# A mixer's output product from f32 to f32r in three parts, with both operands split into high and low

## The edit

The product of the gated rows with the output weights was one f32 matmul for each 128 rows; it is now three f32r matmuls (high rows with high weights, high with low, low with high). ScalarE makes the high part of `yg` with a copy, and GpSimd the low part with a subtraction, tile by tile. `yg` has one buffer instead of two, and its two parts have two each. During attention GpSimd splits the normed output weights too, and four tensors of a tile instead of three are written to HBM. The stream's `cv`, `thx` and `thg` move to memory that was there before under other names.

```diff
@@ -115,7 +115,7 @@
     tok = sb("tok", [P, TOP1, NT], I32)
     xs = [nc.dram_tensor(f"sorted_rows{l}", (q * P, ROW), FP32).ap() for l, q in enumerate((Q0, Q1))]
     wi_split = nc.dram_tensor("in_weights_split", (FT, P, 2, 2 * D), FP32).ap()
-    wo_kept = nc.dram_tensor("out_weights_normed", (FT, P, D), FP32).ap()
+    wo_kept = nc.dram_tensor("out_weights_split", (FT, P, 2, D), FP32).ap()
     sums_kept = nc.dram_tensor("running_sums", (GROUPS * FT, 2 * SEQ), FP32).ap()
     chosen = [nc.dram_tensor(f"chosen_rows{l}", (TOP1 * TOKENS + SPARE * P, D), FP32).ap() for l in range(2)]
     top = sb("top", [P, NT, 8])
@@ -444,12 +444,14 @@
     w_raw = sb("w_raw", [P, 3 * D], where=atn)
     w_hi = sb("w_hi", [P, 2 * D], F32R, where=atn)
     w_lo = sb("w_lo", [P, 2 * D], F32R, where=atn)
-    w_out = sb("w_out", [P, D], where=atn)
+    w_out = w_raw[:, 2 * D:3 * D]
+    w_out_hi = sb("w_out_hi", [P, D], F32R, where=atn)
+    w_out_lo = sb("w_out_lo", [P, D], F32R, where=atn)
     atn.close()
     s_wraw, s_wkept = sem("mixer_weights_in"), sem("mixer_weights_kept")
     s_whi, s_wlo, s_nw = sem("mixer_weights_high"), sem("mixer_weights_low"), sem("norm_weights_in")
     s_blanked = sem("blank_made")
-    PER_GROUP, WKEPT = FT // GROUPS, 3
+    PER_GROUP, WKEPT = FT // GROUPS, 4
     s_atn = sem("attention_in")
     s_blank = [sem(f"scratch_blank{l}") for l in range(2)]
     BLANK = 16 * SPARE
@@ -504,7 +506,8 @@
                 load(f + 1)
             for n, part in enumerate((w_hi, w_lo)):
                 e.dma_start(wi_split[f, :, n, :], part[:, :].bitcast(FP32)).then_inc(s_wkept, 16)
-            e.dma_start(wo_kept[f, :, :], w_out[:, :]).then_inc(s_wkept, 16)
+            for n, part in enumerate((w_out_hi, w_out_lo)):
+                e.dma_start(wo_kept[f, :, n, :], part[:, :].bitcast(FP32)).then_inc(s_wkept, 16)
             if f == PER_GROUP - 1:
                 blank_rows(0, Q0)
             if f == 2 * PER_GROUP - 1:
@@ -805,11 +808,15 @@
                 e.wait_ge(s_wraw, 32 * (f + 1))
                 if f:
                     e.wait_ge(s_wkept, 16 * WKEPT * f)
-                e.tensor_copy(w_hi[:, :], w_raw[:, 0:2 * D]).then_inc(s_whi, 1)
-                e.tensor_scalar(w_out[:, :], w_raw[:, 2 * D:3 * D], nw[:, f:f + 1], None, ALU.mult)
-                e.wait_ge(s_whi, f + 1)
-                e.tensor_tensor(w_lo[:, :], w_raw[:, 0:2 * D], w_hi[:, :].bitcast(FP32),
-                                ALU.subtract).then_inc(s_wlo, 1)
+                e.tensor_scalar(w_out, w_out, nw[:, f:f + 1], None, ALU.mult).then_inc(s_whi, 1)
+                e.tensor_copy(w_hi[:, :], w_raw[:, 0:2 * D])
+                e.wait_ge(s_whi, 3 * f + 1)
+                e.tensor_copy(w_out_hi[:, :], w_out).then_inc(s_whi, 1)
+                e.drain().then_inc(s_whi, 1)
+                e.wait_ge(s_whi, 3 * f + 3)
+                e.tensor_tensor(w_out_lo[:, :], w_out, w_out_hi[:, :].bitcast(FP32), ALU.subtract)
+                e.tensor_tensor(w_lo[:, :], w_raw[:, 0:2 * D], w_hi[:, :].bitcast(FP32), ALU.subtract)
+                e.drain().then_inc(s_wlo, 1)
             for _ in range(ATTN_MEETS - NORM_MEETS - TAIL_MEETS - 1):
                 g.together()
             g.together()
@@ -1292,7 +1299,7 @@
     e_tok = sb("e_tok", [P, NC - 1, 2, NB], where=mix)
     e_in = sb("e_in", [P, 2, NB, NC - 1], where=mix)
     wi = sb("wi", [P, U, 2, 2 * D], where=mix)
-    wo = sb("wo", [P, 2, D], where=mix)
+    wo = sb("wo", [P, 2, 2, D], where=mix)
 
     wb = sb("wb", [P, 4, D], where=start)
     wb_hi = sb("wb_hi", [P, 4, D], F32R, where=start)
@@ -1310,8 +1317,8 @@
     keep = sb("keep", [P, SEQ], BF16, where=start)
     start.close()
 
-    cv = sb("cv", [P, 2, SEQ], where=stream)
-    thx, thg = sb("thx", [P, SEQ], where=stream), sb("thg", [P, SEQ], where=stream)
+    cv = h32
+    thx, thg = [xn[:, 2 * n:2 * n + 2, :].rearrange("p i d -> p (i d)") for n in range(2)]
     xc = sb("xc", [P, U, SEQ], where=stream)
     sgt = sb("sgt", [P, U, SEQ], where=stream)
     l_mat = sb("l_mat", [P, U, 2, SEQ], where=stream)
@@ -1320,7 +1327,9 @@
     st = sb("st", [P, 2, NC - 1, P], where=stream)
     y_off = sb("y_off", [P, NC - 1, P], where=stream)
     yd = sb("yd", [P, SEQ], where=stream)
-    yg = sb("yg", [P, 2, SEQ], where=stream)
+    yg = sb("yg", [P, SEQ], where=stream)
+    yg_hi = sb("yg_hi", [P, 2, SEQ], F32R, where=stream)
+    yg_lo = sb("yg_lo", [P, 2, SEQ], F32R, where=stream)
     sq = sb("sq", [P, SEQ], where=stream)
     warm = sb("warm", [P, 1], where=stream)
     m_mat = outs[:, :, :].rearrange("p (s h) t -> p s h t", s=2)
@@ -1646,6 +1655,7 @@
          "x", "z", "sum_diffs", "conv_first", "taps", "tanh_x", "tanh_z", "x_conv", "silu_z", "decay_mat", "m_mat",
          "x_turned", "x_dt", "x_decayed", "state_sums", "states", "y_off", "y_off_scaled", "y", "y_skip", "y_gated",
          "squares", "squares_summed", "out")]
+    s_yhi, s_ylo = sem("mix_y_high"), sem("mix_y_low")
     s_ones, s_evac, s_zeroed, t_var, t_root, s_tailed = [sem("mix_" + n) for n in (
         "squares_total", "out_kept", "squares_zeroed", "tail_variance", "tail_root", "tail_done")]
     PSZ, PSX, PO, PT, PY = bank[2], (bank[3], bank[4]), bank[5], bank[6], bank[7]
@@ -1723,8 +1733,8 @@
             w = tiles[4]
             if w.live:
                 e.wait_ge(s_o, done(w.g - 2))
-                e.dma_start(wo[:, w.two, :], wo_kept[bass.ds(w.f, 1), :, :]
-                            .rearrange("o p n -> p (o n)")).then_inc(s_wo[w.two], 16)
+                e.dma_start(wo[:, w.two, :, :], wo_kept[bass.ds(w.f, 1), :, :, :]
+                            .rearrange("o p a n -> p (o a) n")).then_inc(s_wo[w.two], 16)
 
         mixer_stream(Engine(e, "sync", None), step, lambda en, b: None)
 
@@ -1789,11 +1799,13 @@
             mm.then_inc(s_off, 1)
         w = tiles[4]
         if w.live:
-            e.wait_ge(s_yg, done(w.g))
+            e.wait_ge(s_ylo, done(w.g))
             e.wait_ge(s_wo[w.two], w.loaded_o)
+            hi, lo = [wo[:, w.two, part, :].bitcast(F32R) for part in range(2)]
             for i in range(TT):
-                mm = e.matmul(token_major((bank[0], bank[1]), i), yg[:, w.two, i * P:(i + 1) * P], wo[:, w.two, :],
-                              start=False, stop=w.end, skip_group_check=True)
+                for n, (l, r) in enumerate(((yg_hi, hi), (yg_hi, lo), (yg_lo, hi))):
+                    mm = e.matmul(token_major((bank[0], bank[1]), i), l[:, w.two, i * P:(i + 1) * P], r,
+                                  start=False, stop=w.end and n == 2, skip_group_check=True)
             mm.then_inc(s_o, 1)
 
     def mixer_pe_between(t, b):
@@ -1842,8 +1854,10 @@
         w = tiles[4]
         if w.live:
             e.wait_ge(s_yg, done(w.g))
+            e.wait_ge(s_o, done(w.g - 2))
+            e.activation(yg_hi[:, w.two, :], yg[:, :], ACT.Copy).then_inc(s_yhi, 1)
             e.wait_ge(s_acc, done(w.g - 1))
-            e.activation(sq[:, :], yg[:, w.two, :], ACT.Square).then_inc(s_sq, 1)
+            e.activation(sq[:, :], yg[:, :], ACT.Square).then_inc(s_sq, 1)
         w = tiles[0]
         if w.live:
             e.wait_ge(s_tap, done(w.g, 3))
@@ -1958,6 +1972,9 @@
                             ALU.mult).then_inc(s_xdec, 1)
         w = tiles[4]
         if w.live:
+            e.wait_ge(s_yhi, done(w.g))
+            e.tensor_tensor(yg_lo[:, w.two, :], yg[:, :], yg_hi[:, w.two, :].bitcast(FP32),
+                            ALU.subtract).then_inc(s_ylo, 1)
             e.wait_ge(s_sq, done(w.g))
             e.wait_ge(s_acc, done(w.g - 1))
             e.tensor_tensor(sq_sum[:, w.b % 2, :], sq_sum[:, w.b % 2, :], sq[:, :], ALU.add).then_inc(s_acc, 1)
@@ -1965,9 +1982,9 @@
         if w.live:
             e.wait_ge(s_yd, done(w.g))
             e.wait_ge(s_sg, done(w.g))
-            e.wait_ge(s_sq, done(w.g - 2))
-            e.wait_ge(s_o, done(w.g - 2))
-            e.tensor_tensor(yg[:, w.two, :], yd[:, :], sgt[:, w.four, :], ALU.mult).then_inc(s_yg, 1)
+            e.wait_ge(s_sq, done(w.g - 1))
+            e.wait_ge(s_ylo, done(w.g - 1))
+            e.tensor_tensor(yg[:, :], yd[:, :], sgt[:, w.four, :], ALU.mult).then_inc(s_yg, 1)
 
     def mixer_pool_between(q, b):
         e = q.e
@@ -1986,7 +2003,7 @@
         t.together()
 
     def mixer_act(a):
-        for s in (s_cv, s_thx, s_thz, s_diff, s_l, s_sq, s_offs):
+        for s in (s_cv, s_thx, s_thz, s_diff, s_l, s_sq, s_offs, s_yhi):
             a.e.drain().then_inc(s, BACK)
         start_act(a.e)
         a.together()
@@ -2003,7 +2020,7 @@
         v.together()
 
     def mixer_pool(q):
-        for s in (s_xdec, s_yg, s_acc):
+        for s in (s_xdec, s_yg, s_ylo, s_acc):
             q.e.drain().then_inc(s, BACK)
         start_pool(q.e)
         q.e.memset(sq_sum[:, 0, :], 0.0).then_inc(s_zeroed, 1)
```

## The computation

```python
y = (Y_diag + Y_off).reshape(b, s, H_, P_) + D_res
y = y.reshape(b, s, INTER)                       # INTER = 4096
yg = y * jax.nn.silu(gate)
var = jnp.mean(yg * yg, axis=-1, keepdims=True)
yn = norm_w * (yg * jax.lax.rsqrt(var + EPS))
return yn @ out_proj_w.T                         # 4096 -> 256
```

## The kernel as it stood

| what | value |
| --- | --- |
| median of 3 executions | 2514.99 us (2511.31 to 2516.11) |
| the profiled execution: time, span | 2512.04 us, 2510.2 us |
| busy over the span: PE, DVE, ACT, POOL | 78%, 67%, 58%, 36% |
| busy in the stream from 1400 to 1900 us: PE, DVE, ACT, POOL | 488.31, 432.90, 415.77, 235.19 us |
| granted TensorE clock from 1400 to 1900 us | 0.98 |
| one step: from one `cv` on ACT to the next (starts at 1600.68 and 1608.73) | 8.05 us |
| chain that ended last: PE, DVE, ACT | 56%, 13%, 10% of the span |

### Its profile

How to read it: one execution, slowest core, us unless ns; L and a number is a source line. 1 busy time by engine, 2 the same in 40 slices (tenths; PEclk the granted TensorE clock), 3 DMA queues, 4 the chain that set the end, 5 groups by cost and what they waited for, 6 DMA issues and landing times.

```text
span 2510.2 us, 45756 instructions
## 1 busy us (share of the span) xinstructions
PE 1960.5 (78%) x12107; PEld 1604.7 (64%) x12107; DVE 1673.6 (67%) x3630; ACT 1452.5 (58%) x3953; POOL 901.4 (36%) x832
## 2 busy tenths in 40 slices
PE   4786868687469256999999999999999976049990
PEld 4565656566357245888878887888788864037770
DVE  5666756566324567888888888888888867023445
ACT  1563717364124155888878887888888851025550
POOL 0110203021343110444444444444444434755550
PEclk8897968798589677999999999999999988579995
DMA  3160573022333402444434443444344434234557
GB/s 121 51 184 18 185 200 117 18 84 87 156 100 108 137 5 85 140 150 147 147 124 147 150 149 124 143 150 150 126 143 148 150 98 129 101 114 146 155 156 247
DMA packets 168211, 319.51 MB, mean 127 GB/s; under 512 B 20176, under 2 KB 110288, under 8 KB 165776
## 3 DMA queue, kind: packets, MB, share of 16 engines
q1 hardware_dynamic: 153584, 278.31, 34.8%
q0 software_dynamic: 14496, 39.73, 4.4%
HBM read 231.68 MB, written 86.29 MB: 127 GB/s over the span
## 4 chain that ended last, share of the span: by engine, by line
PE 56%; DVE 13%; ACT 10%; issue 8%; POOL 5%; DMA 4%; PEldq 1%; DVEq 1%; ACTq 1%; PEld 1%; SPq 1%; POOLq 0%
PE bank L1741 13%; PE bank L1795 7%; PE bank L1014 5%; PE bank L1769 5%; POOL sorted_rows L1127 5%; ACT work L669 4%; PE bank L1043 3%; PE bank L1788 3%; PE bank L1781 3%; PE bank L1755 3%; DVE nmax L589 2%; PE bank L1764 2%; PE bank L998 1%; PE bank L741 1%; PEldq L142 1%
## 5 line engine op out<-in xcount | busy, mean ns | idle before, releaser
L1741 PE MATMUL bank<-h_hi,wi 128*128 128x512 f32 x1024 | 402.5, 434 | 1.0 <-ACTq L142 1.0
L1903 DVE SCALAR_TENSOR_TENSOR cv<-bank,cw,cv 128x511 f32<-128x511 f32 (+2 forms) x384 | 287.5, 749 | 84.7 <-ACT cv L1836 49.7
L1830 ACT ACTIVATE l_mat<-l_mat,cum_tok 128x128 f32<-128x128 f32 x1024 | 315.7, 429 | 0.0
L1222 DVE SCALAR_TENSOR_TENSOR experts_sg<-experts_th,bank 128x96 f32<-128x96 f32 (+2 forms) x190 | 53.8, 283 | 331.0 <-ACT experts_th L1092 330.9
L1955 POOL TENSOR_TENSOR xdec<-xdt,dec_tok 128x384 f32<-128x384 f32 x128 | 107.8, 842 | 463.7 <-DVE xdt L1893 463.7
L1970 POOL TENSOR_TENSOR yg<-yd,sgt 128x512 f32<-128x512 f32 x128 | 228.1, 1782 | 77.4 <-DVE yd L1910 77.4
L1795 PE MATMUL bank<-wo,yg 128*128 128x256 f32 x1024 | 242.4, 380 | 0.3 <-POOL yg L1970 0.3
L1131 POOL DMA_INDIRECT chosen_rows<-experts_yo,experts_xt x174 | 167.7, 964 | 191.4 <-ACT experts_yo L1099 187.5
L1741 PEld LDWEIGHTS bank<-h_hi,wi 128*128 128x128 f32 x1024 | 194.5, 190 | 62.4 <-issue 24.4
L1741 PE MATMUL bank<-h_lo,wi 128*128 128x512 f32 x512 | 202.6, 396 | 0.0
L1795 PEld LDWEIGHTS bank<-wo,yg 128*128 128x128 f32 x1024 | 184.8, 190 | 20.6 <-POOL yg L1970 0.7
(11 more groups left out here) (293 smaller groups left out, 4888.1 us busy)
## 6 DMA issues: line engine op xcount, KB each, us to landing
wi<-in_weights_split SPq DMA_DIRECT2D x128, 512.0 KB, 3.5
l_mat<-running_sums SPq DMA_DIRECT2D x128, 512.0 KB, 4.5
experts_xt<-sorted_rows SPq DMA_DIRECT2D x174, 129.0 KB, 2.1
experts_got<-chosen_rows SPq DMA_DIRECT2D x32, 512.0 KB, 8.0
wo<-out_weights_normed SPq DMA_DIRECT2D x128, 128.0 KB, 2.0
sorted_rows<-blank SPq DMA_DIRECT2D x5, 2709.0 KB, 26.6
w_raw<-in_wi SPq DMA_DIRECT2D x32, 256.0 KB, 2.6
in_weights_split<-w_hi SPq DMA_DIRECT2D x32, 256.0 KB, 2.8
```

Source lines behind the costliest of these rows:

```text
L1741: mm = e.matmul(dst[:, :], l, r[:, k, tok], start=(n == 0), stop=(n == 3 * KD - 1))
L1830: last = e.activation(part, part, ACT.Relu, bias=cum_tok[:, c, hh, bass.ds(w.g, 1)], scale=-1.0)
L1903: e.scalar_tensor_tensor(out=cv[:, w.two, n:SEQ], in0=PSX[w.two][:, 0:SEQ - n], scalar=cw[:, bass.ds(w.f, 1), TAPS - 1 - n], in1=cv[:, w.t ...
```

## A guess before measuring

It took a ScalarE-VectorE ring of 8.05 us per step as the bound, with TensorE's saving and the added work absorbed in waits and only the last tile's chain growing near 2 us: 2516 us, between 2500 and 2530.

## On the chip

New time over old: 1.0058, so slower.

The kernel after takes 2529.56 us (median) against 2513.44 us for the kernel before on the same chip: 1.0058 times as long, with a 95% interval of 1.0038 to 1.0078. That is 14.6 us more (0.0058 times 2513.44). The profiled execution took 2529.56 us, with a span of 2527.7 us.

A forecast was written before the change was run, and what follows sets the result against it.

The forecast's parts named there:

- no change: Whole kernel: time stays at 2516 us, between 2500 and 2530; chance 0.53 for within 0.2%.
- The faster product shortens nothing, because ScalarE and VectorE form a ring that sets the step: Mixer's stream: cv, taps, thx to next cv close in 8.05 us; product's 0.35 us saving only lengthens TensorE's wait.
- The copy fits into ScalarE's wait for the taps: Mixer's stream: ScalarE's added copy, about 0.63 us, lands between exp and thx, inside the 1.26 us wait.
- The subtract ends 3.7 us after `cv` starts, and the product waits about 0.2 us: Mixer's stream: GpSimd's added subtract takes 1.28 us; the shorter product repays its wait of about 0.2 us.
- The way to slower that the prediction named: Stream: subtract beyond 1.8 us, late product and transposes, 0.1 to 0.2 us per step, about 2535 us; slower had 0.26.
- GpSimd has room for it: Mixer's stream: GpSimd can take the added subtract of 1.28 us.
- The weights' split in attention is off the path: Attention: the split adds about 1 us per tile, in time that GpSimd spends waiting.
- Only the last tile's chain grows, by about 2 us: End of the mixer's stream: last tile's chain grows by 0.63 + 1.28 + 0.3 - 0.35, near 2 us.

## Review

### Why the prediction was right about TensorE and wrong about no change

The prediction was 2516 us, within 2500 to 2530 us, with no change as the likeliest case. The measured 2529.56 us lie 0.44 us inside the upper edge of that range, and the kernel is clearly slower, by 0.58% (0.38% to 0.78%). What cost the time is no term of the prediction's sum, so that it lies in the range by luck. The main cause is on GpSimd: the added subtract delays its summing of the squares until VectorE's `xc` (the instruction that makes `xc` from `thx` and `cv`), and `xc`, which starts second, is held up. One extra GpSimd subtract put into the kernel before, with nothing else of the change, cost 0.59% (0.38% to 0.80%); the kernel after without its subtract was within 0.19% (0.03% to 0.36%) of the kernel before.

- **"The faster product shortens nothing, because ScalarE and VectorE form a ring that sets the step" (`cv` on ScalarE, three taps on VectorE, `thx` and the rest on ScalarE up to the next `cv`): right.** TensorE's part of a step became shorter by about 0.3 us: from the end of the state products to the start of the last matmul of the next projection it took 2.73 us before (1604.60 to 1607.33) and 2.44 us after (1606.29 to 1608.73). Its wait ahead of the transposes rose from 0.43 to 0.72 us and more. With half of the product left out of the kernel before, 0.86 us per step, the time was 0.9998 times as long (0.9985 to 1.0011). A TensorE that is 98% busy in the stream, 488.31 us of the 500 us from 1400 to 1900 us, was still not the limit; the idle weight load ahead of the transposes gave it away.
- **"The copy fits into ScalarE's wait for the taps": right.** It took 0.65 us, and the wait for the taps fell from 1.26 to 0.84 us but stayed.
- **"The subtract ends 3.7 us after `cv` starts, and the product waits about 0.2 us": right but for the wait.** The subtract took 1.28 us and ended 3.61 us after (1601.83 to 1605.44); the product began at 1606.05 us with no wait for it. Nor does the 0.2 us follow from the prediction's own figures, in which the product began only 3.76 us after `cv`. The way to slower that the prediction named, a subtract stretched beyond 1.8 us that makes the product late, did not happen.
- **"GpSimd has room for it": the step that failed.** There was room in GpSimd's sum of busy time, 235 of 500 us, but not at that place in the step. The summing of the squares used to run from 1603.10 us for 1.27 us, during the taps; it now starts when the subtract ends, at 1605.40 us, and is still running when `xc` starts at 1606.12 us. `xc` lost 0.44 us of the 0.57 us for which they overlap. Over the whole stream `xc` rose from a median of 692 ns to 1213 ns.
- **Why 0.5 us per step became only 8.1 us in the stream (first to last `thx`, 1046.2 to 1054.3 us):** VectorE's wait for `cv` absorbed most of it. In the stream VectorE's busy time grew by 53.0 us (907.2 to 960.2), while its idle time fell by 44.9 us; 41.6 us of that is the wait for `cv` ahead of the first tap (46.1 to 4.5 us). From then on VectorE hardly waits for another engine, and its own instructions set the step. The chain of waits agrees: VectorE has 35% of it, where it had 13%.
- **"The weights' split in attention is off the path": borne out, though it adds 1.6 us per tile and not 1 us.** GpSimd needs 9.3 us per weight tile instead of 7.7 us there (from one tile's first instruction to the next), and the waits for GpSimd in attention changed by 0.6 us at most: 17.5 instead of 16.9 us in VectorE's output, 20.4 instead of 20.3 us in TensorE's projections.
- **"Only the last tile's chain grows, by about 2 us": too small by 4 us.** The drain, in which the pipeline empties behind the last `thx`, grew by 6.2 us (31.0 to 37.2). The last tile's chain from `yg` to the product's end grew by 2.96 us: 2.03 for copy and subtract (2.2 were foreseen) and 0.93 for the product, which was to become faster. The product took 2.94 us instead of 2.01 us, at a granted clock of 0.50 instead of 1.00, after TensorE had been idle for 2.79 us. The other 3.2 us were put at nothing: with no new tile to fill the time, GpSimd's own order sets the pace, and subtract, summing and the next `yg` run one right behind the other. From one `yg` to the next the last three tiles took 5.46 and 4.48 us instead of 3.96 and 4.04 us. With the extra subtract in the kernel before, for which no product waits, they took as long: 5.45 and 4.45 us. Without the subtract the drain was 3.5 us shorter, and the last product took 2.13 us, at a clock of 0.75, so that most of the product's loss goes with the subtract too. Of the 2.7 us that stayed, 0.8 lie behind the last product, where nothing was changed; how the rest is shared between ScalarE's copy and other causes was not separated.

What the kernel after without its subtract still lost, 0.19%, is about 5 us; the 2.7 us of the drain, 0.11%, lie inside its interval, and no other part was traced.

The moved buffers are cleared: with that move alone the kernel before took 0.9994 times its time (0.9982 to 1.0005), and `xc` 693 ns.

That a VectorE instruction with two operands in SBUF contends with a GpSimd instruction that reads SBUF, and that the order of issue decides who waits, stands in the Trainium skill, "SBUF — State Buffer", section "Who interferes with whom". This case's traces agree, from both sides: before, `xc` started 0.04 us ahead of `yg` and kept its 0.69 us, while `yg` took 1.79 us; after, the summing came first and kept its 1.29 us, while `xc` took 1.13 us. The taps, which take one operand from PSUM, run beside the subtract unharmed, at 0.75 us each as before. The Trainium skill, "SBUF — State Buffer", section "Summary: rules for kernel authors", says that the second one to issue is blocked fully until the first finishes. Here it lost 77% of the overlap by the records (0.44 of 0.57 us), and the measurement stands.

### What to carry to other kernels

Ask of work that is moved to GpSimd not only whether the engine has idle time, but beside which VectorE instructions it and everything queued behind it will now run; here instructions with two operands in SBUF on both engines paid for their overlap, and the one that started second paid. Such a wait does not show as idle time (2.5 us before `xc` in 60 steps, in both kernels): it stands in the profile as a longer instruction, so compare the mean and median of one instruction before and after. A busy share of 98% on TensorE proved nothing about the step here; an idle weight load with nothing ahead of it was the hint, and one run with part of the matmuls left out the test. Where a pipeline empties, an engine with room in every full step can set the pace, as GpSimd did in the drain.

### What the runs showed of the hardware

- The loss of the second starter is a little less than the overlap, by nearly the same amount on both engines: `xc` lost 0.44 of 0.57 us to the summing, and before the change `yg` lost about 0.52 us (1.79 us against its 1.27 us in the drain, where nothing overlapped it) of the 0.65 us that it shared with `xc`. With the extra subtract in the kernel before, `xc` lost 0.48 of 0.61 us. The difference is 0.13 us each time; what happens in it is not shown.
- An f32r matmul of 128x256 followed the one before it after 0.12 us in the stream (the low rows' matmuls, every third one, start at 1606.37, 1606.73, 1607.09 and 1607.45 us, at a granted clock of 0.99 over the stretch), and after 0.21 us at the clock of 0.50 in the drain (every third one at 2058.75, 2059.39, 2060.03 and 2060.67 us).
